# Third self-attention prepared in eight half groups from one set of statistics, and the last attention's units reordered

**Trace summary.** One profiled execution on the slowest core, in us unless ns is written; L12 is line 12 of the kernel. 1 busy time (PEld: TensorE's weight loads), 2 busy tenths in 40 slices (PEclk: granted clock), 3 DMA queues, 4 the chain that ended last, 5 costly groups with the idle time before them and its releaser, 6 DMA issues.

```text
span 1023.1 us, 20181 instructions
## 1 busy us (share of the span) xinstructions
PE 875.0 (86%) x7526; PEld 599.0 (59%) x7526; DVE 668.1 (65%) x1641; ACT 475.2 (46%) x842; POOL 219.9 (21%) x248
## 2 busy tenths in 40 slices
PE   3799767998878995659979999777769999999998
PEld 2455435665554563544546555445558888888886
DVE  3689745995344898659964554563377676767676
ACT  0354533553213442335434555355446666666665
POOL 4466231542121452115530021200010000000000
PEclk9999998999998998779989999796579999999999
DMA  6200002000000000000010000000000000100001
GB/s 251 83 3 3 1 21 63 2 3 2 1 21 21 2 3 2 1 0 2 3 58 1 1 1 1 1 1 1 1 16 24 23 23 23 29 25 23 23 23 42
DMA packets 8881, 21.09 MB, mean 21 GB/s; under 512 B 1731, under 2 KB 6084, under 8 KB 8422
## 3 DMA queue, kind: packets, MB, share of 16 engines
q1 hardware_dynamic: 7344, 16.28, 5.0%
q10 hardware_dynamic: 1462, 3.76, 0.9%
HBM read 18.98 MB, written 1.05 MB: 20 GB/s over the span
## 4 chain that ended last, share of the span: by engine, by line
PE 68%; DVE 15%; issue 9%; ACT 6%; DMA 1%; POOL 1%; DVEq 0%; ACTq 0%; POOLq 0%
PE PS L1727 8%; PE PS L1729 8%; PE PS L1728 8%; PE PS L1547 5%; PE PS L1570 5%; PE PS L1719 3%; PE PS L1581 3%; PE PS L1699 2%; PE PS L1702 2%; DVE arena L1111 2%; PE PS L1525 2%; PE PS L1590 2%; DVE arena L875 2%; PE PS L1662 1%; PE PS L1488 1%
## 5 line engine op out<-in xcount | busy, mean ns | idle before, releaser
L479 POOL TENSOR_TENSOR arena<-KT,hm 128x1024 f32<-128x1024 f32 x64 | 121.6, 1903 | 164.2 <-PE PS L1559 48.5
L1296 DVE TENSOR_TENSOR arena<-arena,PS 128x512 f32<-128x512 f32 x128 | 88.0, 688 | 79.3 <-ACT arena L766 57.0
L773 ACT ACTIVATE HH<-arena 128x512 fp32r<-128x512 f32 x128 | 81.1, 633 | 97.7 <-DVE arena L1296 97.7
L587 ACT ACTIVATE arena<-PS 128x512 f32<-128x512 f32 x128 | 69.6, 595 | 120.8 <-PE PS L1570 120.8
L1727 PE MATMUL PS<-XH,EH 128*128 128x512 f32 x256 | 99.8, 390 | 0.9 <-DVE arena L1296 0.9
L1728 PE MATMUL PS<-XL,EH 128*128 128x512 f32 x256 | 99.6, 389 | 0.0
L1729 PE MATMUL PS<-XH,EL 128*128 128x512 f32 x256 | 99.6, 389 | 0.0
L1106 DVE TENSOR_REDUCE mx<-PS 128x16 f32<-128x1024 f32 x64 | 78.3, 1223 | 30.8 <-PE PS L1555 15.4
L1289 DVE TENSOR_TENSOR HL<-arena,HH 128x512 fp32r<-128x512 f32 x128 | 87.6, 685 | 0.1
L1111 DVE TENSOR_TENSOR arena<-PS,mx 128x1024 f32<-128x1024 f32 x64 | 77.6, 1213 | 0.7
L1570 PE MATMUL PS<-ident,arena 128*128 128x128 f32 x512 | 70.8, 282 | 8.4 <-ACT arena L580 8.4
(11 more groups left out here) (292 smaller groups left out, 1641.7 us busy)
## 6 DMA issues: line engine op xcount, KB each, us to landing
ctx<-ctx_T_dram SPq DMA_DIRECT2D x12, 512.0 KB, 3.8
EW<-experts_dram SPq DMA_DIRECT2D x32, 192.0 KB, 2.4
W<-pack_dram ACTq DMA_DIRECT2D x1, 2882.0 KB, 14.9
X<-x_dram SPq DMA_DIRECT2D x1, 1024.0 KB, 6.6
arena<-ctx_tok_dram SPq DMA_DIRECT2D x1, 1024.0 KB, 5.0
out_dram<-X SPq DMA_DIRECT2D x4, 256.0 KB, 2.2
W<-pack_dram SPq DMA_DIRECT2D x1, 536.0 KB, 4.0
arena<-mask_qk_dram ACTq DMA_DIRECT2D x1, 512.0 KB
```

Of the source, the lines that this page charges most:

```text
L479: pool.tensor_tensor(Kx[:, par, :, :].rearrange("p b (h k) -> p b h k", k=S), KT64[:, 2 * p:2 * p + 2, :].unsqueeze(2).to_broadcast([P, 2, ...
L773: act.activation(HH[:, g, :], Hf[:, g, :], ACT.Copy).then_inc(hh_sb, 1)
L1296: dve.tensor_tensor(Hf[:, g, :], sG[:, g % 2, :], PS[:, 2 + g % 2, :], ALU.mult).then_inc(hf_sb, 1)
```

**Starting point.**

| what | before |
|---|---|
| median of three executions | 1025.57 us (1025.57 to 1027.51) |
| the profiled execution | 1024.84 us, its span 1023.1 us |
| mean granted TensorE clock | 0.936 |
| TensorE (PE) busy | 875.0 us, 86% |
| VectorE (DVE) busy | 668.1 us, 65% |
| ScalarE (ACT) busy | 475.2 us, 46% |
| GpSimd (POOL) busy | 219.9 us, 21% |
| share of PE in the chain that ended last | 68% |

**Reference program.**

```python
def _rms(x, w): return x * jax.lax.rsqrt(jnp.mean(x * x, -1, keepdims=True) + EPS) * w
# L2F: x is _layernorm(x); 16 heads of 8 features
h = _rms(x, n1_w)
q, k, v = _rms(heads(wq), qn_w), _rms(heads(wk), kn_w), heads(wv)
scores = where(causal, q @ k * HD ** -0.5, -inf)
ao = (softmax(scores) @ v) @ wo.T
ao = ao.at[:, :, :M].set(0.0)
x = x + ao                                   # then the experts (stage L2M)
...
# L3A: 2 heads of 64 features; latents is _layernorm(x), the keys are context and latents
q = ln @ W_q
kv = concatenate([xn @ W_kv, ln @ W_kv], axis=1)
qn, kn = rmsnorm(q, q_gamma) * SCALE, rmsnorm(k, k_gamma)
out = (softmax(masked(qn @ kn)) @ v) @ W_out + b_out
```

**Patch.** L2F takes one set of statistics. GpSimd derives both factors from the variance, and writes the residual Zr itself; VectorE's first normalisation and TensorE's first turn of L2F move into the last steps of the attention before. The preparation runs in eight half groups of two pairs, with double-buffered squares, scaled products and products; the values' copy goes from VectorE to ScalarE; the second reciprocal of the heads' factors is replaced by a multiplication. The wait for all pairs ahead of L2F and L3A is gone, and the pairs wait for their own queries and keys. In L3A the normalised latents have two buffers and are written, turned and copied half a group earlier. In the units VectorE adds after maxima and reciprocals, and TensorE computes the output of t-3 ahead of the values and the transposes.

```diff
-NORMS = [1, 1, 1, 1, 1, 2, 1, 1, 1]
+NORMS = [1, 1, 1, 1, 1, 1, 1, 1, 1]
...
+def made(k, p):
+
+    return NG * ATT[k] + (p // 2 if k == L2F else p // PPG) + 1
...
-        yL = arena2[:, 0:512].rearrange("p (j d) -> p j d", d=D)
+        yL = [arena2[:, 1536 * r:1536 * r + 512].rearrange("p (j d) -> p j d", d=D) for r in range(2)]
...
-        sq = arena[:, 2048:3072]
+        sq = arena[:, 2048:3072].rearrange("p (r c) -> p r c", r=2)
...
-        qkn = arena[:, 0:1024]
...
+        qkn = arena[:, 3072:4096].rearrange("p (r c) -> p r c", r=2)
...
-        pool.wait_ge(k_sb, NG * a + p // PPG + 1 if k != L2F else NG * (a + 1))
+        pool.wait_ge(k_sb, made(k, p))
...
-def rstd_twice(k, g):
...
+def rstd_twice(k, g, first, eps):
...
+    pool.wait_ge(n_tw, u + 2)
     pool.tensor_tensor(t, t, var, ALU.mult).then_inc(n_tw, 1)
-    pool.wait_ge(n_tw, 5 * g + 3)
-    pool.tensor_tensor(t, t, eps_c[:, 0:1].to_broadcast([P, PPG]), ALU.add).then_inc(n_tw, 1)
-    pool.wait_ge(n_tw, 5 * g + 4)
+    pool.wait_ge(n_tw, u + 3)
+    pool.tensor_tensor(t, t, eps_c[:, eps:eps + 1].to_broadcast([P, PPG]), ALU.add).then_inc(n_tw, 1)
+    pool.wait_ge(n_tw, u + 4)
     pool.tensor_tensor(t, t, mhalf[:, 0:PPG], ALU.pow).then_inc(n_tw, 1)
-    pool.wait_ge(n_tw, 5 * g + 5)
+    pool.wait_ge(n_tw, u + 5)
     pool.tensor_tensor(rstd[:, 0, g, :], e, t, ALU.mult).then_inc(n_rstd, 1)
+
+def residual_norm(g):
+
+    pool.wait_ge(n_rstd, norm_no(L2F, g))
+    for j in range(PPG):
+        ins = pool.tensor_scalar(Zr[:, PPG * g + j, :], X[:, PPG * g + j, :], mv[:, 0, g, j, 0:1], rstd[:, 1, g, j:j + 1],
+                                 ALU.subtract, ALU.mult)
+    ins.then_inc(zr_sb, 1)
 
...
+                rstd_of(k, g, 1, ms=g)
+            elif k == L2F:
+                rstd_twice(k, g, rstd[:, 1, :, :], 1)
+                residual_norm(g)
             elif k == L3A:
...
+                rstd_twice(k, g, ve[:, 0, :, :], 0)
...
-    act.activation(rt[:, 0:n], ss[:, 0:n], ACT.Sqrt, scale=0.25).then_inc(root_sb, 1)
+    act.activation(rt[:, 0:n], ss[:, 0:n], ACT.Sqrt).then_inc(root_sb, 1)
...
+def project_l2f():
+
+    def turned_out(g):
+        turn_out(L2F, g, 0, [yTF[:, g % 2, :]], scale=col("c_n1"))
+
+    def squares(u):
+        act.wait_ge(q_ps, NG * 3 + u + 1)
+        wait(act, sums_sb, u - 1)
+        act.activation(sq[:, u % 2, :], PS[:, u % 2, :], ACT.Square).then_inc(sq_sb, 1)
+
+    def values_out(u):
+        act.wait_ge(kv_ps, NG * 3 + u + 1)
+        for h in range(2):
+            half = slice(64 * h, 64 * h + 64)
+            o = Vz[half, 4 * u:4 * u + 4, :, :].rearrange("p b j (u c) -> p (b j) u c", c=16)
+            ins = act.activation(o[:, :, 0:3:2, 8 * h:8 * h + 8],
+                                 PS[half, 2 + u % 2, 0:256].rearrange("p (n t c) -> p n t c", t=2, c=8), ACT.Copy)
+        ins.then_inc(v_sb, 1)
+
+    def heads_out(u):
+        act.wait_ge(qk_turned, u + 1)
+        act.activation(KT64[:, 4 * u:4 * u + 4, :].rearrange("p b k -> p (b k)"), PS[:, 6, 0:256], ACT.Identity,
+                       scale=col("c_kn")).then_inc(k_sb, 1)
+        act.activation(QT[:, 2 * u:2 * u + 2, :].rearrange("p j q -> p (j q)"), PS[:, 5, 0:256], ACT.Identity,
+                       scale=col("c_qn")).then_inc(q_sb, 1)
+
+    turned_out(0)
+    squares(0)
+    for u in range(NU):
+        values_out(u)
+        half_root(u, 64)
+        if u % 2 == 0 and u // 2 + 1 < NG:
+            turned_out(u // 2 + 1)
+        if u + 1 < NU:
+            squares(u + 1)
+        if u > 0:
+            heads_out(u - 1)
+    heads_out(NU - 1)
 
...
-            latents_out(g + 1)
         n = 16 if u % 2 == 0 else 8
         act.wait_ge(z_ss, u + 1)
         act.activation(rt[:, 0:n], ss[:, 0:n], ACT.Sqrt, scale=0.25).then_inc(z_rt, 1)
+        if u % 2 == 0 and g + 1 < NG:
+            latents_out(g + 1)
         if u > 0:
             keys_out(u - 1)
...
-    pipelined([(1, probs_out), (2, context_values), (0, exps)], n=NU)
...
+    pipelined([(2, context_values), (1, probs_out), (0, exps)], n=NU)
...
-    if k > 0 and k not in FFN:
+    if k > 0 and k not in FFN and k not in (L2F, L3A):
...
-    if g == 0:
-        dve.wait_ge(c_ps, 1)
+    if g < 2:
+        dve.wait_ge(c_ps, 1 if g == 0 else NG)
     else:
-        dve.wait_ge(t_ps, turned(L3A, g) - 1)
-    apply(L3A, g, tile_of(X), lambda g, j: yL[:, j, :])
+        dve.wait_ge(t_ps, turned(L3A, g - 2))
+    apply(L3A, g, tile_of(X), lambda g, j: yL[g % 2][:, j, :])
...
         nk = 8
+        if u % 2 == 0 and g + 1 < NG:
+            norm_latents(g + 1)
...
-        if u % 2 == 0 and g + 1 < NG:
-            norm_latents(g + 1)
...
-    pipelined([(3, add), (0, maxima), (1, reciprocals), (4, after)], n=NU)
+    pipelined([(0, maxima), (1, reciprocals), (3, add), (4, after)], n=NU)
...
-
-        def second(g):
-
-            dve.wait_ge(n_done, done_no(k, g))
-            for p in range(PPG * g, PPG * (g + 1)):
-                stats(Zr[:, p, :], p)
-            averages(k, g, 1)
-
-        apply(k, 0, tile_of(X), tile_of(Zr))
-        for g in range(1, NG):
-            apply(k, g, tile_of(X), tile_of(Zr))
-            if g < 3:
-                second(g - 1)
-        apply(k, 0, tile_of(Zr), y_tile, 1, mean=False)
-        second(2)
-        second(3)
...
     dve.wait_ge(rs_sb, 4 * u + 1)
-    dve.tensor_tensor(rs[:, 0:n], rs[:, 0:n], ss[:, 0:n], ALU.mult).then_inc(rs_sb, 1)
+    dve.scalar_tensor_tensor(rn[:, 0:n], rs[:, 0:n], -0.5, rs[:, 0:n], ALU.mult, ALU.mult).then_inc(rs_sb, 1)
     dve.wait_ge(rs_sb, 4 * u + 2)
-    dve.scalar_tensor_tensor(rs[:, 0:n], rs[:, 0:n], 0.25, rt[:, 0:n], ALU.mult, ALU.add).then_inc(rs_sb, 1)
+    dve.tensor_tensor(rn[:, 0:n], rn[:, 0:n], ss[:, 0:n], ALU.mult).then_inc(rs_sb, 1)
     dve.wait_ge(rs_sb, 4 * u + 3)
-    dve.reciprocal(rs[:, 0:n], rs[:, 0:n]).then_inc(rs_sb, 1)
+    dve.scalar_tensor_tensor(rs[:, 0:n], rn[:, 0:n], 1.5, rs[:, 0:n], ALU.add, ALU.mult).then_inc(rs_sb, 1)
     dve.wait_ge(rs_sb, 4 * u + 4)
+
+def project_l2f():
+
+    for u in range(NU):
+        if u % 2 == 0 and u // 2 + 1 < NG:
+            norm_ffn(L2F, u // 2 + 1)
+        dve.wait_ge(sq_sb, u + 1)
+        dve.tensor_reduce(ss[:, 0:64], sq[:, u % 2, :].rearrange("p (n d) -> p n d", d=8),
+                          AX, ALU.add).then_inc(sums_sb, 1)
+        head_factors(u, 64, 8, RMS_EPS, ALU.add)
+        wait(dve, qk_turned, u - 1)
+        dve.tensor_tensor(qkn[:, u % 2, :].rearrange("p (n d) -> p n d", d=8),
+                          PS[:, u % 2, :].rearrange("p (n d) -> p n d", d=8),
+                          rs[:, 0:64].unsqueeze(2).to_broadcast([P, 64, 8]), ALU.mult).then_inc(qkn_sb, 1)
 
...
         if k == L2F:
+            dve.wait_ge(zr_sb, p // PPG + 1)
             dve.tensor_tensor(Zr[:, p, 32:D], Zr[:, p, 32:D], o[:, 32:D], ALU.add).then_inc(x_ready, 1)
...
-        if t == NPAIR + 1 and k + 1 in FFN:
+        if t == NPAIR + 1 and (k + 1 in FFN or k + 1 == L2F):
             norm_ffn(k + 1, 0)
...
-    if bank == 7 or k in FFN:
+    if k != L3F:
         wait(pe, t_sb, before(TURNS, k) + TURNS[k] * g + t)
...
+def project_l2f():
+
+    def heads_turn(u):
+        pe.wait_ge(qkn_sb, u + 1)
+        wait(pe, q_sb, NG * 3 + u if u > 0 else 0)
+        for i in (1, 0):
+            for j in range(2):
+                ins = pe.transpose(PS[:, 5 + i, P * j:P * j + P], qkn[:, u % 2, 256 * j + P * i:256 * j + P * i + P], ident[:, :])
+        ins.then_inc(qk_turned, 1)
+
+    for u in range(NU):
+        g, at_ = u // 2, 2 * P * (u % 2)
+        if u % 2 == 0:
+            pe.wait_ge(t_sb, turned(L2F, g))
+        wait(pe, qkn_sb, u - 1)
+        for j in range(2):
+            ins = pe.matmul(PS[:, u % 2, 256 * j:256 * j + 256], yTF[:, g % 2, at_ + P * j:at_ + P * j + P], w("wqkT"),
+                            start=True, stop=True)
+        ins.then_inc(q_ps, 1)
+        wait(pe, v_sb, NG * 3 + u - 1 if u > 1 else 0)
+        for b in range(4):
+            for h in range(2):
+                ins = pe.matmul(PS[64 * h:64 * h + 64, 2 + u % 2, 64 * b:64 * b + 64],
+                                yTF[:, g % 2, at_ + 64 * b:at_ + 64 * b + 64],
+                                w("wvT").rearrange("p (n t c) -> p n t c", t=2, c=8)[:, :, h, :],
+                                start=True, stop=True, tile_position=(0, 64 * h))
+        ins.then_inc(kv_ps, 1)
+        if u % 2 == 0 and g + 1 < NG:
+            turn(L2F, g + 1, yf_tile, bank=4)
+        if u > 0:
+            heads_turn(u - 1)
+    heads_turn(NU - 1)
 
...
-    turn(L3A, g, lambda j: yL[:, j, :])
+    turn(L3A, g, lambda j: yL[g % 2][:, j, :])
...
+            pe.wait_ge(moe_sb, 4 * NG)
...
-        elif g + 1 < NG:
-            latents_turn(g + 1)
+            if g + 1 < NG:
+                latents_turn(g + 1)
         if u > 0:
...
-    pipelined([(0, scores), (2, values), (1, probs), (3, output)], n=NU)
+    pipelined([(0, scores), (3, output), (2, values), (1, probs)], n=NU)
...
```

(95 more changed lines are left out.)

**Estimate beforehand.** The prediction took the kernel, where changed, as bound by serial chains between engines. Terms of 27 + 7 + 8 = 42 us, with 39 taken off after friction, gave 987 us, range 975 to 1001 us.

**Outcome.** New time over old: 0.9528, so faster.

The changed kernel takes 976.59 us, the median of four executions (975.84 to 981.36), against 1025.57 us before (1025.49 to 1027.51): the ratio is 0.9528, with a 95% interval of 0.9496 to 0.956. That is 49.0 us less; 39 us had been forecast. Of the profiled execution the span is 974.1 us, against 1023.1.

A forecast was written before the change was run, and what follows sets the result against it.

The forecast's parts named there:

- the preparation of the third self-attention: Gap between TensorE's last work ahead of the third self-attention and its first scores: 58.7 to about 32 us, gain about 27.
- the last attention's units: Units repeating every 6.29 us become limited by TensorE's work, about 4.7 us each: 1.6 us over five steps, 8 us.
- friction: Allowance on the whole kernel: of the summed 42 us, only 39 us was taken off.
- the preparation of the last attention: Latents' normalisation, turn and copy leave the chain, wait for x's sum goes: about 3 us for each of three groups, taken as 7.
- The estimate of 3.1 us for a half group on VectorE: Third self-attention's preparation: sum, scaled product, reciprocal, small steps and ScalarE's root take 3.1 us, eight times 25 us.
- The entry: Third self-attention's preparation: first normalisation and turn move into the stage before; entry and exit cost some 4 us.
- the price of the normalisations: Third self-attention's preparation: three normalisations of 1.03 us each, with GpSimd's residual running beside.
- The loop: Last attention's units: an add waits behind the transposes and the next maxima behind the add, repeating every 6.29 us.
- the price of the freed step: Last attention's units: about 4.7 us a step, from three early steps taking 14 us at a granted clock of 0.51.
- The way to the other side: ScalarE makes each half group a closed round of about 7 us and its copies lengthen units: 1030 us; slower given 0.03.

**Why the prediction was right, and where its terms missed.**

The prediction said faster, 987 us (975 to 1001); the changed kernel took 976.59 us, 1.6 us inside the range. The direction and the places were right. Its three terms, for the preparation of the third self-attention, for that of the last attention and for the last attention's units, were 27, 7 and 8 us, less 3 us for friction; they measured 20.1, 10.2 and 16.8. So the first and the last were well off, in opposite directions, and the second by 3 us. That their sum came out in the range is in part luck.

**The main cause of the 49 us** is that closed rounds between engines were cut open in three stages, and that TensorE got its full clock back in the later part of the units (a granted clock of 0.99 there, against 0.53 before). Each was shown by putting one thing back or by doing it alone:

- With the units' orders of before put back, the changed kernel took 994.78 us and the units 52.6 us instead of 35.2, at half clock to their end. With only the new orders in the kernel before, it fell from 1027.08 to 1010.08 us.
- The gap from the last output of the attention before to the first scores of the third self-attention was 58.7 us before and 37.1 us after. With only a wait that lets the products of one half group start when VectorE has read those of the last, as if there were one buffer, it grew to 53.5 us, three quarters of the way back, and the changed kernel took 999.17 us.
- With one buffer of latents in the old place, the changed kernel took 986.04 us, and the preparation of the last attention 44.0 us instead of 35.5.

**The preparation of the third self-attention: 27 us forecast, 20.1 measured.** The gap was to shrink to 32 us. The estimate of 3.1 us for a half group on VectorE was good: the trace has 3.2 us. The entry was good too: the first turn of the stage ran ahead of the last outputs of the attention before. The step that failed is the price of the normalisations, 1.03 us each with only GpSimd's residual beside them. The residual did cost little: a normalisation beside it took 1.23 us, one without it 1.11. But GpSimd had a second job, the spreads of the keys, which now became free to start early, and the third normalisation took 4.47 us beside two of them. Behind it TensorE idled for 5.71 us and ran the next products at half clock, so that one half group took 4.9 us. These two excesses, 3.4 and 1.7 us, make up the 5.1 us by which the gap exceeded 32 us. Holding the spreads back until the last normalisation was done gave the normalisation in 1.10 us and a gap of 34.4 us; of the 2.4 us left, 2.0 are the spreads again, on other instructions. The last 1.4 us of the miss are no cost of the change that the runs show: the last output ended that much later than before, but over the changed kernel and its variants, all with the first normalisation moved ahead, it ended between 398.8 and 400.2 us, and in the two runs without that move at 398.8 and 400.4 us.

The Trainium skill, in "SBUF — State Buffer", section "Who interferes with whom", says that VectorE and GpSimd share a pair of ports to the buffer, that `tensor_scalar` can take both pairs, that an instruction with two inputs in that buffer contends with a GpSimd instruction that reads it, and that who comes second "fully blocks". Beside the spreads the trace agrees: a `tensor_scalar` group took 3.4 us longer beside two spreads of 1.9 us, a `tensor_scalar` and a `scalar_tensor_tensor` grew to 1.41 and 0.98 us when the spreads were moved onto them, and a `tensor_reduce`, which the page holds free of it, took 0.67 us as ever while a spread began beside it. Beside the residual it shows no such full wait: four `tensor_scalar` instructions took 0.34 to 0.43 us each among GpSimd's of 0.8 us, against 0.34 us alone.

**The preparation of the last attention: 7 us forecast, 10.2 measured.** The reading was right that normalisation, turn and copy formed part of the chain of each group. Put back, they cost 8.5 us, with the lower clock that came with them. The other 1.7 us fit the clock of the first products. Before, TensorE idled for 3.5 us ahead of the first query product, which waited until the last expert's sum had been added to x and for a copy of ScalarE behind that. After the change that product follows the sum by 0.14 us instead of 2.26, as the chains of waits show, first before, then after:

```profile
644.14 1.14 DVE part L1264 x4
647.54 2.05 PE PS L1385 x2
```

```profile
625.74 1.14 DVE part L1285 x4
627.02 1.10 PE PS L1436 x2
```

The granted clock of the stage's first 6.5 us or so was 0.56 before, 1.00 after, and 1.00 too with the latents put back. The 2.1 us of the entry itself lie ahead of the first query product, and so not in the 10.2 us. The term was too small because it left the entry without a price of its own, and because, from about 3 us for each of three groups, it took 2 us off for TensorE's work, which did not come back as a limit; TensorE's granted clock was 0.98 over the stage, against 0.86 before.

**The units: 8 us forecast, 16.8 measured.** The loop was read rightly: an add waits for an output behind the transposes, and the next maxima stand behind that add. Cutting it at TensorE was enough: with VectorE's old order beside the new ones of TensorE and ScalarE the kernel took 974.95 us, no slower. The step that failed is the price of the freed step. It was taken from three early steps at a granted clock of 0.51, 4.7 us each, as if the clock were a property of the stage. At half clock that price was near: in the kernel whose products wait for the half group before, the freed steps of the units took 4.96 us at a clock of 0.50, and these units, at half clock for 33.1 of their 42.3 us, were 9.8 us shorter than before. In the changed kernel the clock came back to full after 15.4 us, and the late steps took 3.11 us, no longer limited by TensorE but by exponentials, transposes and the copy between them.

**The way to the other side** that was named, a closed round through ScalarE, did not happen. ScalarE was busy for 20.5 of the 37 us of the gap, and its root came late in one half group, by 0.4 us. Undone one by one, the parts cost about 17 us (units), 16 us (the products' buffer, by the gap) and 8.5 us (latents, by their stage). What the fewer statistics, the missing reciprocal and the values' copy on ScalarE gave each was not tried.

**What stays open:** when the full clock returns in the units. With the new orders and the same instructions there, the half clock lasted 14 to 20 us in the changed kernel and three of the runs, and some 25 and 36 us in two others (one buffer of latents; products that wait), neither of which touched the units, with TensorE busy for over 90% of that time each time. The runs show that it never came back with the old orders in the changed kernel, where TensorE was busy for 70% of the second part, and that in the kernel before it was lost again after TensorE had worked for only 0.25 us of two; they do not show what decides the moment with the new ones. It moved the units between 34.3 and 42.3 us, and the single-step costs above carry that scatter.

**What to carry to other kernels.**

Look for a round that closes through two engines' program orders. Here it was enough to cut one link, by a second buffer or by moving one instruction ahead of a wait; the price of the step afterwards must be taken at the clock that the freed engine will get, not at that of the waiting one. When an engine's input gets ready earlier, ask what that engine will start next and beside what: here GpSimd's early spreads cost VectorE 3.4 us. Give a range of clock for any stage in which TensorE idles in each step.

**What the runs showed of the hardware.**

- TensorE can be busy for the whole of a stretch at half clock. In the changed kernel, from 673 to 678 us:

```profile
673.00:678.00 5.00, 5.00 (x53) 3.49 (x56) 2.07 (x7) 2.79 (x12) 0.00 (x0) 0.50 0.02 3
```

  and for 33 us in the kernel whose products wait for the half group before:

```profile
678.90:712.00 33.10, 31.90 (x320) 21.45 (x320) 14.23 (x53) 19.22 (x68) 1.22 (x2) 0.50 0.01 2
```

  Both are in the units, whose products are small (scores of 64x128, from 64x64 weights).
- Four `tensor_scalar` instructions of VectorE, 1.1 us together, took 1.23 us beside GpSimd's own `tensor_scalar` of the residual (0.8 us each) and 4.47 us beside its two spreads (`tensor_tensor`, 1.9 us each). So it was not GpSimd's being busy that set the loss. The two GpSimd instructions differ in length and in kind, and no run here parts the two.
